# Two plain experts run tile by tile behind the last layer norm, with the distance softmax in two groups

## The edit

Behind each x2 tile TensorE now does its dot products, expert 0, the next tile's transposes, and expert 1. Each expert has one bank; ScalarE copies every product out (expert 1's into rows that are no longer used). Expert 1's split weights go to a third home, where the adjacency matrix was, and its split on GpSimd comes after tile 0 of x2 and not after tile 3. In the last layer the order of VectorE's steps is new, with the first step of the norm on its own ("center"). The softmax is done for tiles 0 to 3 and for tile 4, with the low splits of the first units in between.

```diff
+    def w_home(s):
+        return {PRE + 1: 2, stage_out: 1}.get(s, s % 2)
...
+    LAST_STEPS = [("add", 0), ("stats", 0), ("center", 0), ("norm", 0), ("add", 1), ("stats", 1),
+                  ("stats2", 0), ("center", 1), ("norm2", 0), ("norm", 1)]
+    for i in range(1, T - 1):
+        LAST_STEPS += [("add", i + 1), ("stats", i + 1), ("x2T", i - 1), ("stats2", i), ("center", i + 1),
+                       ("norm2", i), ("norm", i + 1)]
+    LAST_STEPS += [("x2T", T - 2), ("stats2", T - 1), ("norm2", T - 1)]
...
+        split_w.append([sb(f"w2_{part}", [128, K, D], F32R) for part in ("hi", "lo")])
...
+        unit_w = halves[2:4] + [[a[:, :, :] for a in t1_w]] + halves[0:2] + halves[4:6]
+        second = [layer_rows[:, 1, n, :] for n in range(3)] + [b_out_row[:, :], out_norm_row[:, :]]
...
                 pool.tensor_tensor(xm[:, i, :], xm[:, i, :], h[:, i, :], ALU.add).then_inc(x2_ready, 1)
-                if i == 3:
+                if i == 0:
                     split_stage(PRE + 1)
...
             def take_first(t):
-                act.wait_ge(tile_full, t + 1)
-                act.activation(h[:, t, :], expert_bank(t)[0:TP, :], ACT.Copy).then_inc(first_taken, 1)
+                act.wait_ge(tile_full, 2 * t + 1)
+                act.activation(h[:, t, :], expert_bank(0)[0:TP, :], ACT.Copy).then_inc(first_taken, 1)
+            def take_second(t):
+                act.wait_ge(tile_full, 2 * t + 2)
+                act.activation(second[t], expert_bank(1)[0:TP, :], ACT.Copy).then_inc(second_taken, 1)
...
+            distances(range(T - 1), 1)
+            hi_of_tile(("x2T", T - 1), T - 1, x2_c)
+            take_first(T - 2)
+            act.wait_ge(layer_full, T * LAYERS)
             first_unit_hi(0)
+            take_second(T - 2)
             first_unit_hi(1)
+            distances(range(T - 1, T), 2)
...
+            dots_of(range(T - 1), dots_bank[0:TP, :])
+            dve.wait_ge(dist_ready, 1)
+            shifted(0, T - 1)
+            inverse(0, 2)
+            lo_of_tile(("x2T", T - 1), T - 1, x2_c)
+            inverse(2, T - 1)
+            logits(0, T - 1)
+            unit_lo_of(0, 0)
             dve.wait_ge(bank_full, after("d", 1))
+            dots_of(range(T - 1, T), bank("d", 1)[0:TP, 0:EXPERTS])
+            unit_lo_of(1, 0)
+            dve.wait_ge(dist_ready, 2)
+            shifted(T - 1, T)
+            inverse(T - 1, T)
+            logits(T - 1, T)
             s_lo()
...
             for t in range(T):
-                dve.wait_ge(tile_full, T + t + 1)
+                dve.wait_ge(second_taken, t + 1)
                 dve.wait_ge(first_scaled, t + 1)
-                dve.scalar_tensor_tensor(out=h[:, t, :], in0=expert_bank(t)[0:TP, :],
-                                         scalar=attn_t[:, t, 1:2], in1=h[:, t, :],
-                                         op0=ALU.mult, op1=ALU.add).then_inc(tile_free, 1)
+                dve.scalar_tensor_tensor(out=h[:, t, :], in0=second[t], scalar=attn_t[:, t, 1:2],
+                                         in1=h[:, t, :], op0=ALU.mult, op1=ALU.add).then_inc(tile_free, 1)
...
                 if l + 1 == LAYERS:
+                    turn_x2(0)
                     layer_tile(T - 1)
-                    turn_x2(0)
...
-            for i in range(1, T):
-                turn_x2(i)
-                expert_tile(0, i - 1)
+            for i in range(T):
                 if i < T - 1:
                     dots_early(i)
-            dots(start_job(("d", 1))[0:TP, 0:EXPERTS], T - 1).then_inc(bank_full, 1)
-            expert_tile(0, T - 1)
-            pe.wait_ge(stage_split, PRE + 2)
-            for t in range(T):
-                pe.wait_ge(first_taken, t + 1)
-                expert_tile(1, t)
+                else:
+                    dots(start_job(("d", 1))[0:TP, 0:EXPERTS], T - 1).then_inc(bank_full, 1)
+                expert_tile(0, i, first_taken)
+                if i < T - 1:
+                    turn_x2(i + 1)
+                expert_tile(1, i, second_taken)
...
+                elif PAIR_BANK[name] < 2:
+                    pe.wait_ge(first_taken, T)
+                    pe.wait_ge(second_taken, T)
                 elif PAIR_BANK[name] < T:
-                    pe.wait_ge(tile_free, PAIR_BANK[name] + 1)
+                    pe.wait_ge(layer_free, T * LAYERS)
```

More of the change, by code:

```diff
@@ L171, in gps_kernel @@
                    ("hT", 3), ("hT", 4)]
-    LAST_STEPS = [("add", 0), ("stats", 0), ("add", 1), ("stats", 1), ("norm", 0), ("add", 2), ("norm", 1),
[4 rows of a table removed]
+    LAST_STEPS = [("add", 0), ("stats", 0), ("center", 0), ("norm", 0), ("add", 1), ("stats", 1),
[4 more added lines that the diff above has]
+    LAST_STEPS += [("x2T", T - 2), ("stats2", T - 1), ("norm2", T - 1)]
     def ln_index(group, i):
@@ L301, in gps_kernel @@
         graph.close()
-        unit_more = [[sb(f"unit{n}_{part}", [128, HALF, D], F32R) for part in ("hi", "lo")] for n in (4, 5, 6)]
+        split_w.append([sb(f"w2_{part}", [128, K, D], F32R) for part in ("hi", "lo")])
+        t1_w = [sb(f"t1_{part}", [128, HALF, D], F32R) for part in ("hi", "lo")]
         t_all = sb("t_all", [128, 4, HALF * D])
         v_r, h_c = rows(2), cols(2)
-        unit_w = [[a[:, k:k + HALF, :] for a in split_w[n]] for n in range(2) for k in (0, HALF)]
-        unit_w += [[a[:, :, :] for a in pair] for pair in unit_more]
+        halves = [[a[:, k:k + HALF, :] for a in split_w[n]] for n in range(3) for k in (0, HALF)]
+        unit_w = halves[2:4] + [[a[:, :, :] for a in t1_w]] + halves[0:2] + halves[4:6]
+        second = [layer_rows[:, 1, n, :] for n in range(3)] + [b_out_row[:, :], out_norm_row[:, :]]
         block = {"B11": raw[0][:, 0:HALF, :], "B21": raw[0][:, HALF:K, :],
@@ L455, in gps_kernel @@
         first_scaled = sem("first_scaled")
+        second_taken = sem("second_taken")
         tile_full = sem("tile_full")
@@ L591, in split_stage @@
                 pool.wait_ge(stage_hi, s + 1)
-                hi, lo = split_w[s % 2]
+                hi, lo = split_w[w_home(s)]
                 pool.tensor_tensor(lo[:, :, :], raw[raw_slot(s)][:, :, :], hi[:, :, :].bitcast(F32),
@@ L723, in split_stage @@
                 act.wait_ge(raw_loaded[raw_slot(s)], 16 * raw_loads(s))
-                if s >= 2:
+                if s >= 2 and s != PRE + 1:
                     wait_stage_used(s - 2)
-                act.activation(split_w[s % 2][0][:, :, :], raw[raw_slot(s)][:, :, :], ACT.Copy)\
+                act.activation(split_w[w_home(s)][0][:, :, :], raw[raw_slot(s)][:, :, :], ACT.Copy)\
                    .then_inc(stage_hi, 1)
@@ L901, in _ @@
                                        accum_out=x2_sq[:, i:i + 1]).then_inc(x2_sq_ready, 1)
+                        if i >= 2:
+                            take_second(i - 2)
                     elif step == "hT":
@@ L904, in _ @@
                     elif step == "x2T":
-                        if i < 4:
-                            x2_f_of(i)
+                        x2_f_of(i)
                         hi_of_tile(("x2T", i), i, x2_c)
-                    if step == "x2T" and i >= 2:
-                        take_first(i - 2)
-                    if (step, i) == ("norm2", 2):
+                        if i >= 1:
+                            take_first(i - 1)
+                    if last and (step, i) == ("stats", 0):
                         split_stage(PRE + 1)
@@ L913, in _ @@
                     split_stage(stage_l(l + 1))
-            take_first(T - 2)
-            act.wait_ge(x2_sq_ready, T)
-            for t in range(T):
[L918 to L926, removed]
             def unit_hi_of(u):
@@ L938, in first_unit_hi, with distances @@
                     act.wait_ge(t_ready, t_index(u))
-                if u < 4:
-                    act.wait_ge(tile_full, T * (u // 2 + 1))
+                if u in (3, 4):
+                    act.wait_ge(tile_full, 2 * T - 1)
+                elif u in (5, 6):
+                    act.wait_ge(tile_full, 2 * T)
                 unit_hi_of(u)
+            def distances(tiles, group):
+                act.wait_ge(x2_sq_ready, tiles[-1] + 1)
+                act.wait_ge(dots_scaled, group)
+                for t in tiles:
+                    ins = act.activation(attn_t[:, t, :], attn_t[:, t, :], ACT.Relu, bias=x2_sq[:, t:t + 1])
+                link(ins)
+                at = slice(tiles[0], tiles[-1] + 1)
+                act.activation(attn_t[:, at, :], attn_t[:, at, :], ACT.Sqrt).then_inc(dist_ready, 1)
+            distances(range(T - 1), 1)
+            hi_of_tile(("x2T", T - 1), T - 1, x2_c)
+            take_first(T - 2)
+            act.wait_ge(layer_full, T * LAYERS)
             first_unit_hi(0)
+            take_second(T - 2)
             first_unit_hi(1)
+            distances(range(T - 1, T), 2)
+            act.wait_ge(s_ready, 1)
+            act.activation(s_hl[0][:, :, :, :, 0:TP].rearrange("p s k a n -> p (s k a) n"),
```

(85 more changed lines are left out.)

## The computation

```python
x2 = x + gnn(xn, edges) + mix(xn)
z  = layernorm(x2)                                  # 625 x 512
dist   = norm(z[:, None, :] - positions[None])      # 625 x 128
attn   = softmax(scales / (dist + 0.1), axis=-1)    # 128 experts
out    = einsum('tn,td,nde->te', attn, z, value_weight)
result = x2 + out @ out_W.T + out_b
```

## The kernel as it stood

| what | value |
| --- | --- |
| median of 3 runs | 1935.49 us (1931.99 to 1935.77) |
| profiled execution, its span | 1933.75 us, 1931.7 us |
| TensorE (PE) busy | 1889.8 us, 98% |
| VectorE (DVE) busy | 1572.8 us, 81% |
| ScalarE (ACT), GpSimd (POOL) busy | 598.2 us (31%), 729.1 us (38%) |
| one tile product of 12 matmuls, 267.58 to 270.37 us | 2.79 us |
| PE's last matmul of the last layer starts, its next transposes start | 275.00 us, 279.20 us |

### Profiler output for the unedited kernel

The page is one execution under the profiler, slowest core; times in us unless marked ns, Lnnn a source line. Parts: engine busy times, 40 slices in busy tenths (PEclk is TensorE's granted clock), DMA queues, the critical chain, the costliest instruction groups (busy, mean ns, idle before and its releaser), DMA issues.

```text
span 1931.7 us, 28984 instructions
## 1 busy us (share of the span) xinstructions
PE 1889.8 (98%) x8737; PEld 1526.6 (79%) x8737; DVE 1572.8 (81%) x2062; ACT 598.2 (31%) x700; POOL 729.1 (38%) x331
## 2 busy tenths in 40 slices
PE   6999989999999999999999999999999999999999
PEld 6887777777777777777777777777777777777777
DVE  6665778988888888888888888888888888888886
ACT  5242236232322323232322322323222323232321
POOL 1125444433333333333333333333333333333330
PEclk8999989999999999999999999999999999999999
DMA  4121211222222222222222222222222222222211
GB/s 149 44 58 36 82 44 55 99 82 81 81 82 83 80 87 87 77 86 87 87 87 87 79 84 78 85 78 85 87 84 79 87 87 87 87 86 77 84 57 49
DMA packets 46925, 153.46 MB, mean 79 GB/s; under 512 B 5504, under 2 KB 5629, under 8 KB 46516
## 3 DMA queue, kind: packets, MB, share of 16 engines
q1 hardware_dynamic: 46900, 153.13, 24.1%
HBM read 151.83 MB, written 1.28 MB: 79 GB/s over the span
## 4 chain that ended last, share of the span: by engine, by line
PE 93%; DVE 3%; ACT 1%; DMA 1%; issue 1%; POOL 1%; DVEq 0%; SPq 0%; ACTq 0%
PE psum L1413 30%; PE psum L1412 29%; PE psum L1414 29%; PE psum L1471 2%; PE psum L1626 2%; DMA xm<-x 1%; PE psum L1434 1%; POOL w_lo L593 0%; DVE h L1273 0%; DVE h L1276 0%; DVE bn L1014 0%; DVE h L1024 0%; DVE h L1262 0%; DVE work L1279 0%; DVE h L1330 0%
## 5 line engine op out<-in xcount | busy, mean ns | idle before, releaser
L1360 DVE SCALAR_TENSOR_TENSOR h<-psum,attn,h 125x512 f32<-125x512 f32 x819 | 606.1, 747 | 226.6 <-PE psum L1414 219.5
L1412 PE MATMUL psum<-w_hi,r_hi 128*125 128x512 f32 x1606 | 635.6, 396 | 5.5 <-DVE h L1360 2.8
L1413 PE MATMUL psum<-w_hi,r_lo 128*125 128x512 f32 x1606 | 637.4, 397 | 0.0
L1414 PE MATMUL psum<-w_lo,r_hi 128*125 128x512 f32 x1606 | 636.0, 396 | 0.0
L670 POOL TENSOR_TENSOR t_all<-raw 128x1024 f32<-128x1024 f32 x126 | 305.1, 2421 | 786.6 <-DVE unit_lo L989 664.4
L1412 PEld LDWEIGHTS psum<-w_hi,r_hi 128*125 128x125 f32 x1606 | 299.5, 187 | 84.3 <-DVE h L1360 3.7
L1413 PEld LDWEIGHTS psum<-w_hi,r_lo 128*125 128x125 f32 x1606 | 298.8, 186 | 74.9
L1414 PEld LDWEIGHTS psum<-w_lo,r_hi 128*125 128x125 f32 x1606 | 298.4, 186 | 74.8
L1413 PE MATMUL psum<-unit_hi,r_lo 128*125 128x512 f32 x882 | 347.6, 394 | 0.0
L1412 PE MATMUL psum<-unit_hi,r_hi 128*125 128x512 f32 x882 | 347.2, 394 | 0.0
L1414 PE MATMUL psum<-unit_lo,r_hi 128*125 128x512 f32 x882 | 345.9, 392 | 0.0
(11 more groups left out here) (204 smaller groups left out, 1246.4 us busy)
## 6 DMA issues: line engine op xcount, KB each, us to landing
raw<-L_ffn_value_weight SPq DMA_DIRECT2D x252, 512.0 KB, 3.7
raw<-L_mix_w_qkv SPq DMA_DIRECT2D x3, 1024.0 KB, 9.2
raw<-L_gnn_Wr_t SPq DMA_DIRECT2D x3, 1024.0 KB, 12.8
raw<-L_gnn_Wl_t SPq DMA_DIRECT2D x3, 1024.0 KB, 6.9
raw<-L_ffn_value_weight SPq DMA_DIRECT2D x2, 1024.0 KB, 4.7
xm<-x SPq DMA_DIRECT2D x1, 1250.0 KB
h<-x SPq DMA_DIRECT2D x1, 1120.0 KB
out<-xm SPq DMA_DIRECT2D x5, 224.0 KB
```

The source lines that it names most:

```text
L1360: dve.scalar_tensor_tensor(out=h[:, t, :], in0=bank_at(PAIR_BANK[name])[0:TP, :], scalar=weight(p, kind, t), in1=h[:, t, :], op0=ALU.mult, ...
L1412: pe.matmul(dest, lhs[0], rhs[0], start=start, stop=False, **more)
L1413: pe.matmul(dest, lhs[1], rhs[0], start=False, stop=False, **more)
L1414: return pe.matmul(dest, lhs[0], rhs[1], start=False, stop=stop, **more)
```

## On the chip

New time over old: 1.0028, so close to no change.

The changed kernel takes 1938.97 us (median of 12 runs, 1937.68 to 1940.4) against 1933.18 us of the kernel before in the same session: ratio 1.0028, 95% interval 1.002 to 1.0036. It is slower by about 5.4 us (0.0028 x 1933; the medians differ by 5.8 us), where 10.5 us less was forecast.

What follows compares the result with a forecast made beforehand. TensorE was taken to bound the kernel; its plain expert products end some 14 us earlier, but 4 us return as waits for VectorE. Sum: 1935.5 - 10.5 = 1925 us, range 1919 to 1932 us.

Steps and rivals of the forecast that it cites:

- What bounds the kernel, and where the gain can lie: TensorE, busy 98% of the span, bounds; only its losses at the layer-norm-to-experts handover can be won, ceiling about 15.6 us.
- Two products behind each tile keep TensorE fed, and it sets the pace at 7.4 us a tile: At the x2 tiles: TensorE has about 7.4 us of work per tile, VectorE about 6.5 us, so TensorE hardly starves.
- VectorE passes cost 0.55 to 0.75 us each: Per x2 tile: VectorE's passes take 0.55 to 0.75 us each, about 6.5 us in all, like two in the earlier trace.
- The combine is moved, not removed: Ahead of the expert pairs: VectorE must still do softmax, low splits and combine, so not all of the gain survives.
- The combine starts at 318 us, 10 us earlier: Before the first pair: last x2 normalization at about 300 us, combine about 318; banks come 10 us earlier, not 14.
- Five more copies on ScalarE are off the chain: At the handover: the five added ScalarE copies are off the chain; no time is charged for them.
- The clock stays up: At the handover: TensorE hardly starves, so its clock should stay up; low clock had lost about 3.5 us.
- The rival named: At the x2 tiles: in-order ScalarE and VectorE queues leave 1 to 2 us gaps, clock low, about 1942 us; slower 0.07.

## Review

### Why the prediction was wrong

The forecast was 1925 us, 10.5 us faster than 1935.5 us (the median of the first three runs of the kernel before; twelve give 1933.18 us); measured was 0.28% (about 5.4 us) slower. Main cause of the slowdown: VectorE passes that read two SBUF tensors are held up while GpSimd runs a tensor pass, and the change put such passes, all on the chain to the first pair of experts, under GpSimd passes. With the two GpSimd splits of the plain experts' weights cut short and the passes that combine the plain experts reading PSUM again, both at once, the kernel took 1933.58 us, ratio 0.9998 to the kernel before, against 1.0028 with the change as it is.

That accounts for 5.8 us of a miss of about 16; 3.9 us of it came with the short splits alone, which is clear of the noise. The other 10 us is gain that never came, even with both hold-ups gone: there the combine started 3.9 us earlier and not 10. This part is read from the traces; no run removed it. The forecast's 10.5 us is itself half a microsecond more than the 10 us that its text gives for the combine, without a reason.

- *What bounds the kernel, and where the gain can lie* (TensorE, at the handover from the last layer norm to the experts): right. Outside the handover nothing of the change shows.
- *Two products behind each tile keep TensorE fed, and it sets the pace at 7.4 us a tile*: fed is right from the second tile on. From 290 to 300 us it was 9.94 of 10 us busy at full clock; between tiles its waits were 0.7 us or less. VectorE was not the faster one: it came round to the same step every 7.8 us (center passes at 286.17, 294.00 and 301.81 us), where 6.5 us was forecast; 1.32 us of each round was a wait for ScalarE.
- *VectorE passes cost 0.55 to 0.75 us each*: this step failed. The two passes named for it took 0.75 us with GpSimd idle and 1.18 us with GpSimd busy, so the price was that of passes alone, and the change moved passes under GpSimd. The center passes of the first two tiles (the first step of the norm) took 3.11 and 4.06 us, because GpSimd split the weights of experts 0 and 1 (4.61 and 4.50 us) meanwhile; TensorE waited 5.8 us for its first transposes. With short splits the passes took 0.75 and 0.72 us and the ratio was 1.0008.
- *The combine is moved, not removed*: this failed too, for it also got dearer, 8.12 us for five passes and not 3.37 us. Its input moved from PSUM to SBUF while GpSimd made the weight sums of the first pair. Reading PSUM it took 3.39 us (ratio 1.0019, its interval overlapping that of 1.0028); reading the same SBUF rows while GpSimd was held idle, 3.4 us (but the sums then came late, ratio 1.0032).
- *The combine starts at 318 us, 10 us earlier*: this is the step that failed for the gain. It started at 330.81 us in the changed kernel. With both hold-ups gone and the later start of that execution (0.55 us) taken off, it started at 324.4 us: the last normalization came at 302.9 us and not at 300, and the way from there took 21.6 us and not 18. Of the way in the changed kernel, 6.8 us are waits for ScalarE (2.5, 1.4 and 2.9 us). That ScalarE's in-order part of the softmax now sets this way is read from the trace; no run shortened it. TensorE ended its plain products 10 us earlier there, where 14 us was forecast, and so reached its waits earlier: 10.7 us of waits in all against 12.1 us before, with about as much lost to clock (some 5.4 and 5.6 us).
- *Five more copies on ScalarE are off the chain*: wrong in a small part. The last of them stands behind the exponentials, and TensorE waits 2.1 us for it.
- *The clock stays up*: half right. It is full from 290 to 330 us, but after each of the two long waits it is low: 9.22 us busy at 0.70 from 340 us is 2.8 us lost. This makes a late combine dearer than its own length.
- *The rival named* (gaps of 1 to 2 us before every tile, at a low clock): the sign came out, the mechanism did not. VectorE had its gap of 1.32 us, but TensorE had none of that size between tiles.

The trace of before held the warning. The center pass took 1.35 us once, where it takes 0.72 us elsewhere, and again it ended 0.55 us after a GpSimd pass (272.91 us):

```profile
271.61 1.30 POOL L654 TENSOR_TENSOR xm<-xm,h 125x512 f32<-125x512 f32 x1 [2.93 <-DVE h L1280]
272.11 1.35 DVE L1273 SCALAR_TENSOR_TENSOR h<-h,mean_var,layer_rows 125x512 f32<-125x512 f32 x1
```

The Trainium skill, "SBUF — State Buffer", section "Who interferes with whom", states the rule: "A DVE instruction with two SBUF inputs contends with a GpSimd instruction that reads SBUF". The trace agrees: 3.11 and 4.06 us beside GpSimd's splits, 0.72 us without.

Two SBUF inputs are not the only case. The second normalization, which reads one SBUF tensor and took 0.55 us alone, took 1.88 us at 297.39 us and 1.18 us at 304.98 us in the kernel before, and 1.40 us at 309.23 us after the change. Each time it ended 0.28 or 0.29 us after a GpSimd pass, as here in the kernel before:

```profile
294.46 4.53 POOL L593 TENSOR_TENSOR w_lo<-raw,w_hi 128x2048 fp32r<-128x2048 f32 x1
297.39 1.88 DVE L1024 TENSOR_SCALAR h<-xm,mean_var,ln_rstd 125x512 f32<-125x512 f32 x1
```

### What to carry to other kernels

When a change moves a pass on a shared chain, price it beside what the neighbour engines will run at its new place, not by its mean. Look for one operation with two durations in the trace before, and see what ran on the neighbour engine during the longer one. Moving an operand from PSUM to SBUF to free a bank is not free on VectorE while GpSimd works, and feeding the busiest engine earlier is not enough: here its plain products ended 10 us earlier and nothing was gained, as the chain that must empty its banks came only 3.9 us earlier.

### What the runs showed of the hardware

- The hold-up is until the end of the other's pass, not a sharing of speed: in the changed kernel four slow groups of VectorE passes ended 0.54 to 0.55 us after the GpSimd pass did, whatever the overlap. The profile books the hold as VectorE's busy time, so no wait shows in the list of waits.
- Inputs and operation decide. The combine passes, with one PSUM and one SBUF tensor, ran at 0.68 us (3.39 us for five) under a GpSimd pass, and the statistics pass over one SBUF tensor at 266.52 us took its usual 0.69 us while GpSimd ran from 265.42 to 270.03 us. The second normalization, a TENSOR_SCALAR over one SBUF tensor, was held (1.18 to 1.88 us, 0.55 us alone).
- GpSimd's passes got longer too: beside the combine that read SBUF two of its weight sums took 2.81 and 2.62 us, beside the one that read PSUM 2.40 and 2.36 us.
- Relieving one such pass exposed the next: with the combine back on PSUM, the pass behind it, which makes the low part of the first weight sum from two SBUF tensors, met GpSimd's last sum and took 3.33 us and not 1.21 us.
